# Row gathers queued two tiles ahead, and the residual and shared-expert rows merged into the output by scatter, in an attention and mixture-of-experts layer

## The edit

Four things change in the expert part. The gather of tile t+1 (no longer that of tile t) is issued ahead of the nine pieces of tile t; the gathers of tiles 1 and 2 are issued before the loop. The residual rows are stored straight into the output, and x1_rows is gone. The shared expert's rows are evicted by ScalarE and VectorE without addition, half each, into the four buffers that the routed rows use, and GpSimd adds them to the output by the same indirect scatter, on the same queue. The computation of the weights' indices (idx_w) stands ahead of that of the rows' indices in VectorE's order, and has a semaphore of its own, so that GpSimd issues the first nine pieces before the rows' indices are there; TensorE multiplies the parts of the row indices (`invert`) two ahead of the last shared gate-up quarter and two behind it.

```diff
                         if m >= 1:
                             k = m - 1
                             sp.wait_ge(s_x1, 4 * (k + 1))
-                            sp.dma_start(out=d_x1[128 * k:128 * (k + 1), :],
+                            sp.dma_start(out=d_out[128 * k:128 * (k + 1), :],
                                          in_=x1[k % 2][:]).then_inc(s_x1st[k % 2], 16)
...
-                    for s in range(NST + 1):
-                        if s < NST:
-                            if s >= 2:
-                                sp.wait_ge(s_ye[0], 2 * (s - 1))
-                                sp.wait_ge(s_ye[1], 2 * (s - 1))
-                            sp.dma_start(out=xin[s % 2][:],
-                                         in_=d_x1[128 * s:128 * (s + 1), :]).then_inc(s_xin[s % 2], 16)
-                        if s >= 1:
-                            k = s - 1
-                            sp.wait_ge(s_ye[0], 2 * (k + 1))
-                            sp.wait_ge(s_ye[1], 2 * (k + 1))
-                            sp.dma_start(out=d_out[128 * k:128 * (k + 1), :],
-                                         in_=x1[k % 2][:]).then_inc(s_acc[k % 2], 16)
...
+                    pool.iota(idx_s[:], [[128, NST]], base=0, channel_multiplier=1).then_inc(s_cpool, 1)
...
                     def scatter(t, s):
 
-                        g = Y0[t] + s
+                        g = y_no(t, s)
                         d = d_no(t, s, 3)
                         if g == 0:
-                            pool.wait_ge(s_acc[0], 16 * 4)
-                            pool.wait_ge(s_acc[1], 16 * 4)
+                            pool.wait_ge(s_cpool, 11)
+                            pool.wait_ge(s_x1st[0], 16 * 4)
+                            pool.wait_ge(s_x1st[1], 16 * 4)
                         elif s == 0:
                             for j in range(4):
-                                if len(range(j, g, 4)):
-                                    pool.wait_ge(s_yst[j], 16 * len(range(j, g, 4)))
+                                pool.wait_ge(s_yst[j], 16 * len(range(j, g, 4)))
                         pool.wait_ge(s_ye[0], d // 2 + 1)
                         pool.wait_ge(s_ye[1], d // 2 + 1)
+                        rows = (idx_s[:, s:s + 1] if t == 0 else
+                                idx_x[:, CHUNK0[ORDER[t - 1]] + s:CHUNK0[ORDER[t - 1]] + s + 1])
                         pool.indirect_dma_start(
-                            d_out[:],
-                            bass.IndirectOffsetOnAxis(
-                                ap=idx_x[:, CHUNK0[ORDER[t - 1]] + s:CHUNK0[ORDER[t - 1]] + s + 1], axis=0),
-                            ybuf[g % 4][:], None,
+                            d_out[:], bass.IndirectOffsetOnAxis(ap=rows, axis=0), ybuf[g % 4][:], None,
                             bounds_check=last_x, oob_is_err=False, compute_op=ALU.add).then_inc(s_yst[g % 4], 16)
 
+                    pool.wait_ge(s_idxw, 1)
+                    for q in range(9):
+                        weights(1, q)
                     pool.wait_ge(s_idx, 1)
-                    for q in range(8):
+                    gather(1)
+                    for s in range(NST - 1):
+                        scatter(0, s)
+                    for q in range(9, NPC):
                         weights(1, q)
-                    gather(1)
-                    for q in range(8, NPC):
-                        weights(1, q)
+                    scatter(0, NST - 1)
+                    gather(2)
                     for t in range(2, NTILE + 1):
-                        gather(t)
+                        if t < NTILE:
+                            gather(t + 1)
                         for q in range(9):
                             weights(t, q)
...
-                    for k in range(TOPK):
+
+                    def invert(k):
                         pe.wait_ge(s_code, k + 1)
...
+                    invert(0)
+                    invert(1)
                     gate_up(0, 0, 3, shared_rhs, 2)
-                    pe.wait_ge(s_idx, 1)
+                    invert(2)
+                    invert(3)
+                    pe.wait_ge(s_invd, 1)
                     pe.wait_ge(s_mul, 16)
...
+                    def y_evict(t, s):
+
+                        g = y_no(t, s)
+                        if g >= 4:
+                            dve.wait_ge(s_yst[g % 4], 16 * (g // 4))
+                        for co in (1, 3):
+                            dve.wait_ge(s_down, d_no(t, s, co) + 1)
+                            if t == 0:
+                                dve.tensor_copy(ybuf[g % 4][:, co * 512:(co + 1) * 512], psD[1][:]).then_inc(s_ye[1], 1)
+                                continue
+                            cn = CHUNK0[ORDER[t - 1]] + s
+                            dve.tensor_scalar(ybuf[g % 4][:, co * 512:(co + 1) * 512], psD[1][:],
+                                              c_row[:, cn:cn + 1], None, ALU.mult).then_inc(s_ye[1], 1)
```

More of the change, by code:

```diff
@@ L57, in build_program @@
     d_out = nc.dram_tensor("out", [TL, C], F32, kind="ExternalOutput").ap()
-    d_x1 = nc.dram_tensor("x1_rows", [TL, C], F32, kind="Internal").ap()
     d_x2 = nc.dram_tensor("x2_rows", [TL, C], BF16, kind="Internal").ap()
@@ L613, in build_program @@
                 idx_x = EF(nc.sbuf_tensor("idx_x", [128, NCHUNK], I32))
+                idx_s = EF(nc.sbuf_tensor("idx_s", [128, NST], I32))
                 c_hi = EF(nc.sbuf_tensor("c_hi", [128, TOPK, NST], BF16))
@@ L639, in build_program @@
                 s_ye = [sem("ye0"), sem("ye1")]
-                s_acc = [sem("acc0"), sem("acc1")]
+                s_idxw, s_invd = sem("idxw"), sem("invd")
                 s_xg = [sem(f"xgl{j}") for j in range(6)]
@@ L652, in build_program, with y_no @@
                     Y0.append(Y0[-1] + nsub(t))
+                def y_no(t, s):
+                    return s if t == 0 else NST + Y0[t] + s
                 def d_no(t, s, co):
-                    return 4 * s + co if t == 0 else 32 + 4 * (Y0[t] + s) + co
+                    return 4 * y_no(t, s) + co
                 def x_no(t, s, j):
@@ L683, in ffn_sp @@
                                          in_=lnb2[k % 3][:]).then_inc(s_x2d[k % 3], 16)
-                    sp.wait_ge(s_x1st[0], 16 * 4)
-                    sp.wait_ge(s_x1st[1], 16 * 4)
-                    for s in range(NST + 1):
-                        if s < NST:
-                            if s >= 2:
-                                sp.wait_ge(s_ye[0], 2 * (s - 1))
-                                sp.wait_ge(s_ye[1], 2 * (s - 1))
-                            sp.dma_start(out=xin[s % 2][:],
-                                         in_=d_x1[128 * s:128 * (s + 1), :]).then_inc(s_xin[s % 2], 16)
-                        if s >= 1:
-                            k = s - 1
-                            sp.wait_ge(s_ye[0], 2 * (k + 1))
-                            sp.wait_ge(s_ye[1], 2 * (k + 1))
-                            sp.dma_start(out=d_out[128 * k:128 * (k + 1), :],
-                                         in_=x1[k % 2][:]).then_inc(s_acc[k % 2], 16)
                 def ffn_pool(pool):
@@ L789, in ffn_pool @@
                     for j in range(4):
-                        pool.wait_ge(s_yst[j], 16 * len(range(j, NCHUNK, 4)))
+                        pool.wait_ge(s_yst[j], 16 * len(range(j, NST + NCHUNK, 4)))
                 def ffn_pe(pe):
@@ L953, in x_evict @@
                                      psT[0][:].rearrange("p (a b) -> p a b", b=128)).then_inc(s_xe[0], 1)
+                    def y_evict(t, s):
+                        g = y_no(t, s)
+                        if t == 1 and s == 0:
+                            act.wait_ge(s_idx, 1)
+                        if g >= 4:
+                            act.wait_ge(s_yst[g % 4], 16 * (g // 4))
+                        elif g == 0:
+                            act.wait_ge(s_x1st[0], 16 * 4)
+                            act.wait_ge(s_x1st[1], 16 * 4)
+                        for co in (0, 2):
+                            act.wait_ge(s_down, d_no(t, s, co) + 1)
+                            if t == 0:
+                                act.copy(ybuf[g % 4][:, co * 512:(co + 1) * 512], psD[0][:]).then_inc(s_ye[0], 1)
+                                continue
+                            cn = CHUNK0[ORDER[t - 1]] + s
+                            act.activation(ybuf[g % 4][:, co * 512:(co + 1) * 512], psD[0][:], AF.Identity,
+                                           bias=cst[:, 1:2], scale=c_row[:, cn:cn + 1]).then_inc(s_ye[0], 1)
                     for i in range(16):
                         silu(i, h_sh[:, 2 * (i // 4) + (i % 4) // 2, (i % 2) * 512:(i % 2 + 1) * 512], 512)
-                    x_evict(1)
-                    act.wait_ge(s_idx, 1)
+                    for s in range(NST):
+                        y_evict(0, s)
+                        if s == 3:
+                            x_evict(1)
                     for t in range(1, NTILE + 1):
```

(32 more changed lines are left out.)

## What the kernel has to compute

```python
x = x + attention(layernorm(x))              # 16 heads of 128, causal; C = 2048
h = layernorm(x)
scores = sigmoid(h @ gate_w.T)               # 16 experts
_, topk_idx = top_k(scores + expert_bias, 4)
topk_w = take_along_axis(scores, topk_idx)
topk_w = topk_w / sum(topk_w)
combine = zeros(T, 16).at[arange(T)[:, None], topk_idx].set(topk_w)
def swiglu(x, wg, wu, wd):                   # wg, wu: 1024 x 2048, wd: 2048 x 1024
    return silu(x @ wg.T) * (x @ wu.T) @ wd.T
routed = sum(combine[:, e, None] * swiglu(h, w_gate[e], w_up[e], w_down[e]) for e in range(16))
out = x + routed + swiglu(h, sw_gate, sw_up, sw_down)
```

## Baseline

| What | Value |
|---|---|
| time, median of 3 | 2955.17 us (2954.02 to 3066.34) |
| the profiled execution's own time | 2968.77 us |
| its span, slowest core (core 1) | 2966.5 us (cores 2950.4 to 2966.5) |
| TensorE busy with matmuls | 2466.8 us, 83% |
| VectorE, ScalarE, GpSimd busy | 836.7, 708.8, 508.0 us |
| mean granted TensorE clock, core 1 | 0.928 |
| software DMA queue | 298.07 MB, 59.4% of 16 engines' span |
| hardware DMA queue | 54.56 MB, 5.2% of 16 engines' span |

### Its profile

The page is one execution under the profiler, slowest core; times in us unless marked ns, Lnnn a source line. Parts: engine busy times, 40 slices in busy tenths (PEclk is TensorE's granted clock), DMA queues, the critical chain, the costliest instruction groups (busy, mean ns, idle before and its releaser), DMA issues.

```text
span 2966.5 us, 43103 instructions; the slowest of 8 cores (2950.4 to 2966.5 us)
## 1 busy us (share of the span) xinstructions
PE 2466.8 (83%) x16674; PEld 1410.3 (48%) x16674; DVE 836.7 (28%) x1662; ACT 708.8 (24%) x1127; POOL 508.0 (17%) x506
## 2 busy tenths in 40 slices
PE   3999999999775898869899879998688776876765
PEld 1445555555433344425466546565445444543543
DVE  4545555555444234521111111111111111111110
ACT  2334444444444111001112112111111111211110
POOL 0000000000000000102243223232224222421330
PEclk9999999999886898989999999999899988888887
DMA  6231211211006439499797997799789979797977
GB/s 175 96 60 27 46 27 21 52 22 22 15 15 110 153 134 189 64 247 192 128 171 133 178 166 120 128 175 174 126 141 160 177 127 169 126 176 130 157 127 134
DMA packets 84036, 355.38 MB, mean 120 GB/s; under 512 B 32384, under 2 KB 32640, under 8 KB 49024
## 3 DMA queue, kind: packets, MB, share of 16 engines
q0 software_dynamic: 75200, 298.07, 59.4%
q1 hardware_dynamic: 8640, 54.56, 5.2%
HBM read 812.95 MB, written 85.98 MB: 303 GB/s over the span
## 4 chain that ended last, share of the span: by engine, by line
PE 38%; DMA 19%; another core or an unknown queue 5%; issue 2%; POOL 1%; ACT 1%; DVE 1%; SPq 0%; POOLq 0%; DVEq 0%; ACTq 0%
PE psD L864 15%; DMA xg<-x_rows,idx_x 9%; PE psG L852 9%; PE psU L852 8%; DMA ring<-wt,idx_w 8%; PE psG L801 2%; PE psU L801 2%; PE psT L877 2%; DMA xin<-x_rows 1%; POOL ring L730 1%; ACT XTb L952 0%; DMA ring<-swt 0%; ACT XTa L952 0%; DMA bo_bf<-bo 0%
## 5 line engine op out<-in xcount | busy, mean ns | idle before, releaser
L730 POOL DMA_INDIRECT ring<-wt,idx_w x312 | 310.8, 996 | 735.6 <-PE psG L852 352.9
L877 PE MATMUL psT<-ident,xg 128*128 128x128 bf16 x992 | 87.1, 257 | 217.5 <-DMA xg<-x_rows,idx_x 193.3
L224 PE MATMUL psP<-ln1T,wkb 128*128 128x512 bf16 x1024 | 248.0, 388 | 0.0
L852 PE MATMUL psG<-XTb,ring 128*128 128x384 bf16 (+7 forms) x1664 | 219.9, 293 | 33.4 <-DMA ring<-wt,idx_w 33.4
L224 PE MATMUL psP<-wvb,ln1T 128*128 128x512 bf16 x1024 | 242.6, 384 | 0.0
L864 PE MATMUL psD<-ring,hb 128*128 128x512 bf16 x1024 | 230.7, 387 | 6.7 <-DMA ring<-wt,idx_w 5.8
L852 PE MATMUL psG<-XTa,ring 128*128 128x384 bf16 (+8 forms) x1664 | 204.2, 281 | 21.6 <-DMA ring<-wt,idx_w 20.0
L864 PE MATMUL psD<-ring,ha 128*128 128x512 bf16 x960 | 214.6, 385 | 0.0
L852 PE MATMUL psU<-XTb,ring 128*128 128x384 bf16 (+7 forms) x1664 | 209.1, 284 | 0.1
L852 PE MATMUL psU<-XTa,ring 128*128 128x384 bf16 (+8 forms) x1664 | 198.8, 276 | 2.1 <-issue 2.0
L852 PEld LDWEIGHTS psG<-XTb,ring 128*128 128x128 bf16 x1664 | 146.7, 101 | 102.9 <-issue 37.1
(11 more groups left out here) (214 smaller groups left out, 2752.7 us busy)
## 6 DMA issues: line engine op xcount, KB each, us to landing
xsl<-xkv SPq DMA_DIRECT2D x16, 1024.0 KB, 5.2
ring<-swt POOLq DMA_DIRECT2D x12, 1024.0 KB, 32.3
wvb<-wv POOLq DMA_DIRECT2D x4, 2048.0 KB, 17.6
wkb<-wk POOLq DMA_DIRECT2D x16, 512.0 KB, 5.3
wqb<-wq POOLq DMA_DIRECT2D x16, 512.0 KB, 5.4
wo_b<-wo POOLq DMA_DIRECT2D x4, 2048.0 KB, 36.5
xin<-xkv SPq DMA_DIRECT2D x8, 1024.0 KB, 6.4
x_rows<-x SPq DMA_DIRECT2D x8, 1024.0 KB, 4.2
```

The lines of the kernel that those rows point to most:

```text
L224: mm = pe.matmul(psP[g % 2][:], lhs, rhs, start=(ct == 0), stop=(ct == NCT - 1))
L730: pool.indirect_dma_start(ring[slot][:], None, d_wt[:], bass.IndirectOffsetOnAxis(ap=idx_w[:, piece:piece + 1], axis=0), bounds_check=last ...
L852: mm = pe.matmul(ps[g % 2][:, 0:width], w[:, ct, (i // nrhs) * 128:(i // nrhs + 1) * 128], rhs_of(ct, i % nrhs), start=(ct == 0), stop=(ct ...
L877: tp = pe.transpose(psT[j][:, q * 128:(q + 1) * 128], XG[g % 6][:, (8 * j + q) * 128:(8 * j + q + 1) * 128], ident[:])
```

## Forecast, written ahead of the run

Behind 1345 us the prediction took TensorE and the software queue feeding it to bind in turn. It summed 2955 - 90 (gathers) - 10 (shared part) = 2855 us, range 2800 to 2925 us; faster by over 2% had 0.74.

## On the chip

New time over old: 0.9636, so faster.

| What | Before | After |
|---|---|---|
| time, median of 4 each | 2957.05 us | 2856.02 us |
| undisturbed runs | 2954.02 to 2958.92 us, mean 2956.0 | 2839.99 to 2862.26 us, mean 2848.5 |
| profiled execution: span of the slowest core | 2966.5 us (core 1) | 2860.6 us (core 0) |
| median span of cores 4 to 7 | 2955.7 us | 2828.4 us |

The ratio of the undisturbed runs is 0.9636, with a 95% interval of 0.9583 to 0.9689: the change makes the kernel faster. In some executions, one of the four behind each median among them, the cores of one die ran at a lower clock than those of the other and the kernel took longer; "undisturbed" are those without this, they alone are compared, and of a disturbed profile only cores 4 to 7, which it left alone, are read.

What follows compares the result with a forecast made beforehand.

Steps and rivals of the forecast that it cites:

- 90 us for the gathers: Routed tiles: gathers issued one tile earlier remove practically all 193 us of TensorE's waits before transposes; 90 us kept as gain.
- 10 us for the shared expert's part: Shared expert's part: net gain of 10 us after VectorE's waits go and waits for scatters replace them.
- the queue cannot give back all of the 193 us: Software queue in routed tiles: about 160 us of slack from rate dips, so part of the gain becomes waits for weights.
- just half is kept: Routed tiles: of the 193 us of gather waits, 90 us taken as kept, half, bounded by 160.
- 26.4 us of waits for VectorE's additions: Shared part: these waits go; evictions from the fifth row block on wait instead for the scatter four before.
- Earlier indices of weights bring nothing by themselves: Start of the routed weights: having their indices earlier was given no gain of its own.
- The forecast's main rival: Eight added scatters far exceed 6 us each, first tiles delayed some 60 us: 3000 us; no separate chance given.

## Afterwards

### Why the prediction was right in its sum, and where its steps missed

The forecast was 2855 us, from 90 us for the gathers and 10 us for the shared expert's part, and the median was 2856.02 us. That the two differ by 1 us is luck: undisturbed runs took 2840 to 2862 us, with a mean of 2848.5, and so 107 us less than before and not 100. Point by point:

- **The main cause is the place of the gathers in the software queue, as predicted.** Before, TensorE stood 193.3 us in the routed tiles before the transposes of the next tile's rows, because each gather was issued only a tile ahead, behind scatters and three pieces of weights. With only the gathers moved a tile further ahead in the old kernel, it took 2862 us instead of 2952: 90 of the roughly 107 us. With everything else of the change kept and only the gathers put back, the waits for rows were there again with 207 us on one core, and its routed tiles lasted 1620.7 us against 1525.1; the median of four cores rose from 2828.4 to 2924.4 us.

- **That the queue cannot give back all of the 193 us held; that just half is kept was a choice.** I had taken 90 us, bounded by about 160 us from the dips of the queue's rate. The bound is worked out, the half is not: no row gave it, and that the gathers alone brought the same 90 us is luck in the size. On the core just named, 207 us of waits for rows turned into 89 us more waiting for weights (52 to 141 us), and its routed tiles gained 96 us; the other 22 us went into more busy time (6 us) and short gaps. The reading that carried this: full slices move about 171 GB/s before and after, only the dips were there to be filled, and the mean rose from 154 to 162 GB/s. The Trainium skill, in "DMA: Bandwidth & Descriptors", section "Two DMAs through the same engine are not ordered", says that within one queue of one DMA engine descriptors start in order. The traces agree: the gather of the first routed tile landed after 59.5 us behind nine pieces of weights and after 6.5 us where the queue was nearly drained.

- **The clock's share was left out of the sum, and came to nearly nothing.** Behind a wait of 23.6 us sixteen transposes took 1.86 us at a granted clock of 0.50, the lower level of 1.2 GHz; without a wait they take 1.06 us, at 2.4 GHz. So they became cheaper: with the gathers put back all transposes of one core's routed tiles are busy for 84.4 us, with the whole change for 64.9. But the new waits for weights stand before other matmuls and take this back: the down matmuls rose from 447.8 to 459.5 us and the gate matmuls from 419.3 to 431.0, and all of them together from 1322.1 to 1328.3.

- **The shared part's 10 us were about the right size by a wrong route.** I expected the 26.4 us of waits for VectorE's additions to go and waits for scatters to take their place. No such wait came: the shared scatters landed after some 9 us, and the first routed tile began 37 us earlier on one core than before, 32 us earlier than with the gathers alone. Half of this was lost again later, for that core's routed tiles took 1525 us with this part and 1511 us without it; which piece of the part costs these 14 us isn't shown. The net is some 14 to 18 us (2862.4 with the gathers alone, 2848.5 with all), within the spread of the runs of the full change, 2840 to 2862.

- **"Earlier indices of weights bring nothing by themselves" was wrong, and this step failed outright.** With the first nine pieces held back until the rows' indices were there, and nothing else changed, the ratio to the kernel before was 0.9762 instead of 0.9636, some 37 us worse (2881 to 2893 us against 2840 to 2862), and worse than the old shared part with moved gathers (2862). TensorE waited 32 to 43 us for the first gather on the four cores read. The forecast put this term at nothing without a reason, and did not ask what the queue does meanwhile: it stood empty for some 60 us, and then took nine pieces at once, with the gather and the shared scatters behind them. So this part of the change carries the shared part: without it, adding the shared rows by scatter is a loss.

The two misses in the shared part largely cancelled: one took a cost for certain that did not come, the other took the early pieces for worthless. The forecast's main rival, that the eight added scatters take far more than a piece's 6 us each and push the kernel to 3000 us, did not come either: they took longer than a piece, some 9 us, and did not delay the first tile.

What stays open: of the waits for weights that remain, some go with the queue's load (with the routed scatters emptied of data they fell from 141 to 101 us and the kernel took 2780 us), and some do not. In that run the DMA share was only 0.83. That the ring of 13 slots, one tile deep, can't use the pauses of tiles without an expert would fit, but a deeper ring wasn't tried. The order of GpSimd's own program would fit too: with the whole change it stood 431.4 us on one core until rows to scatter were evicted (408.5 us with the scatters emptied), and the last three pieces of a tile, which the down matmuls need, stand behind these scatters in its program. Issuing these pieces ahead of the scatters wasn't tried.

### What to carry to other kernels

A small transfer in a shared in-order queue costs what stands ahead of it, so place it by its deadline and not by its size. To size the gain of removing such a wait, ask how much idle time the queue itself has: the full-slice rate and the dips gave a bound of 160 us for a 193 us wait, and about 90 were kept. And look at when the queue is empty: an index that lets big transfers start in that pause can be worth more than the waits visible on the compute engine.

### What was not expected of the hardware

- With practically no weights moved, TensorE's busy time in the same matmuls fell from 1328.3 to 1268.8 us and the granted clock rose from 0.94 to 1.00: short waits, none over 11 us on that core, cost some 60 us beside the 141 us that they last. Only the gate and down matmuls, before which the waits stood, became faster; the up matmuls took 407.1 and 407.2 us.
- Seven of the eight added scatters, of 1 MB each with addition to the output, landed within 9 to 10 us at the median when the queue ahead of them was nearly empty; with the first nine pieces of weights held back, the first two scatters took 67.7 us at the median, behind these nine pieces and three gathers.
